# Table split through PSUM, moved step order, and a sample-interleaved DRAM layout for the last chunk of a DLRM tower

### Which function is being tuned?

```python
e = stack([tbl_f[ids[:, f]] for f in range(27)], axis=1)     # (2048, 27, 128)
x = einsum('bfd,bgd->bfg', e, e)
z = x[:, tril_i, tril_j]                                     # 351 pairs, k=-1
h = concatenate([z, dense_ctx], axis=1)                      # 367
h = maximum(h @ W_top1 + b_top1, 0)                          # 512
h = maximum(h @ W_top2 + b_top2, 0)                          # 256
y = h @ W_top3                                               # 1
```

### Which lines change?

The split of the tables takes one step more: ScalarE copies the high part into PSUM in pieces of four blocks, and VectorE subtracts it from there. In the steady order, layer 1 begins ahead of the products, the two halves of layer 2 and the turns alternate, and two products move behind the last turn; the one-hots made ahead move too. At the start the ids come in two pieces, and ScalarE's table is loaded sooner. In the last chunk an entry's four samples lie side by side in DRAM: a store writes pieces of 32 numbers, and one read brings all four samples of an entry, where four reads did. The first ReLU of the last chunk's tile 0, and half of that of tile 1, go to VectorE.

```diff
-STEPS = SELECTS + [("turn1", 0)] + PRODUCTS[0:4] + [("layer1", 0)] + PRODUCTS[4:6] + [
-         ("turn1", 1), ("layer1", 1)] + PRODUCTS[6:8] + [("turn1", 2), ("layer2", 0), ("turn1", 3), ("turn1", 4),
+STEPS = SELECTS + [("turn1", 0), ("layer1", 0)] + PRODUCTS[0:4] + [("turn1", 1), ("layer1", 1)] + PRODUCTS[4:6] + [
+         ("turn1", 2), ("layer2", 0), ("turn1", 3), ("layer2", 1), ("turn1", 4)] + PRODUCTS[6:8] + [
          ("layer3", 0)] + PRODUCTS[8:]
...
-LAST_BY_POOL = [[0, 4, 2], [0, 0, 4]]
-ONE_HOT_AFTER = {1: [0], 3: [1], 5: [2], 7: [3, 4, 5]}
+LAST_BY_POOL = [[0, 1, 2], [0, 0, 2]]
+ONE_HOT_AFTER = {0: [0, 1, 2], 3: [3, 4], 5: [5]}
...
-        z_last = [nc.dram_tensor(f"z_last{j}", (QUAD, NG1 * NG1, NQ_TILE), F32, kind="Internal").ap()
+        z_last = [nc.dram_tensor(f"z_last{j}", (NG1 * NG1, QUAD, NQ_TILE), F32, kind="Internal").ap()
...
+        def store_last(eng, j, s, done):
+            eng.dma_start(z_last[j][:, s].rearrange("(f g) u -> f g u", g=NG1), z_half[j][s:MS:QUAD, s]
+                          ).then_inc(done, 16)
+        def load_last_spans(eng, j, c, done):
+            r0, r1 = KPARTS[c]
+            spans = z_last[j][NF * r0:NF * r1].rearrange("(r e) s u -> r e (s u)", e=NF)[:, 0:SPAN]
+            eng.dma_start(packed_last[0:SPAN * (r1 - r0), c, j * TILE:(j + 1) * TILE], spans).then_inc(done, 16)
...
-            sp.dma_start(ids_all[:], ids_gathered).then_inc(ids_loaded, 16)
-            sp.dma_start(ids_first[:], ids_selected[:, 0:CHUNK]).then_inc(ids_first_loaded, 16)
+            sp.dma_start(ids_all[:, 0:TILES * NG], ids_gathered[:, 0:TILES * NG]).then_inc(ids_begun, 16)
...
-                load_rest(sp, packed_last, cols, z_last[j], last_ready[j][REST])
-                for s in range(QUAD):
-                    load_spans(sp, packed_last, j * TILE, z_last[j], 0, s, last_ready[j][0])
+                load_last_spans(sp, j, 0, last_ready[j][0])
+                load_last_rest(sp, j, 0, last_ready[j][REST])
...
+            def copy_hi(i):
+                act.wait_ge(hi_made, i + 1)
+                for at, (table, first, n) in enumerate(LO_PIECES):
+                    if table == i:
+                        at_least(act, lo_made, at - LO_RING + 1)
+                        rows = slice(BLOCK_AT[i] + first, BLOCK_AT[i] + first + n)
+                        copy(ps_hi[at % LO_RING][0:RP, 0:n * DIM],
+                             table_hi[:, rows, :].rearrange("p b d -> p (b d)").bitcast(F32)).then_inc(hi_copied, 1)
...
-            act.wait_ge(ids_loaded, 16)
-            act.wait_ge(ids_narrowed, 1)
-            act.dma_start(ids16.rearrange("i (k s) -> (i k) s", s=CHUNK), ids_narrow[:]).then_inc(ids16_stored, 16)
+            act.dma_start(ids_all[:, TILES * NG:], ids_gathered[:, TILES * NG:]).then_inc(ids_loaded, 16)
+            act.wait_ge(ident_made, 1)
+            copy(h1[0:1, 0, 0:1], ident[0:1, 0:1])
...
+            def last_relu1(j):
+                for n in range(N1) if j == 0 else range(1, N1, 2):
+                    dve.wait_ge(l1_made, 2 * (CHUNKS - 1) + (N1 if j == 0 else N1 + n + 1))
+                    dve.tensor_scalar(h1[:, n, j * TILE:(j + 1) * TILE], ps_last1[j][n],
+                                      b1_sb[:, n:n + 1], 0.0, ALU.add, ALU.max).then_inc(last_h1_by_dve, 1)
...
-                rows = slice(BLOCK_AT[i], BLOCK_AT[i] + BLOCKS[i])
-                dve.wait_ge(hi_made, i + 1)
-                dve.tensor_tensor(table_lo[:, rows, :].rearrange("p b d -> p (b d)"), raw_table(i),
-                                  table_hi[:, rows, :].rearrange("p b d -> p (b d)").bitcast(F32),
-                                  ALU.subtract).then_inc(lo_made, 1)
+                for at, (table, first, n) in enumerate(LO_PIECES):
+                    if table == i:
+                        dve.wait_ge(hi_copied, at + 1)
+                        rows = slice(BLOCK_AT[i] + first, BLOCK_AT[i] + first + n)
+                        dve.tensor_tensor(table_lo[:, rows, :].rearrange("p b d -> p (b d)"),
+                                          table_raw[:, rows, :].rearrange("p b d -> p (b d)"),
+                                          ps_hi[at % LO_RING][0:RP, 0:n * DIM], ALU.subtract).then_inc(lo_made, 1)
```

More of the change, by code:

```diff
@@ L50 @@
 RAW_AHEAD = 4
+LO_BLOCKS = 4
+LO_PIECES = [(i, b, min(LO_BLOCKS, n - b)) for i, n in enumerate(BLOCKS) for b in range(0, n, LO_BLOCKS)]
+LO_RING = 4
+LO_AHEAD = 2
 RP_PARTS = [(0, 112), (112, RP)]
@@ L79 @@
          for c, ((r0, r1), (d0, d1)) in enumerate(zip(KPARTS, DENSE_ROWS))]
+READS_LAST = [1 + (d1 > d0) + 3 * (c == REST) for c, (d0, d1) in enumerate(DENSE_ROWS)]
 READS = [QUAD + (d1 > d0) + 3 * (c == REST) for c, (d0, d1) in enumerate(DENSE_ROWS)]
@@ L92, in sets_through, with lo_through @@
     return sum(t <= i for t, _, _ in SETS)
+def lo_through(i):
+    return sum(t <= i for t, _, _ in LO_PIECES)
 PRODUCTS = [("product", n) for n in range(BANKS)]
@@ L199, in dlrm_program @@
         assert 2 * CHUNK == 512 and 2 * len(ps_ids) >= N_SELECTED
+        ps_hi = ps_ids[:LO_RING]
+        assert LO_BLOCKS * DIM <= 512
         ps_last1 = [[ps_t[:, n, :] for n in range(N1)],
@@ L206, in dlrm_program @@
         assert all(ROWS[f] < 2 ** 15 for f in SELECTED)
+        ids_begun = sem("ids_begun")
         ids_loaded = sem("ids_loaded")
@@ L223, in dlrm_program @@
         hi_made = sem("hi_made")
+        hi_copied = sem("hi_copied")
         lo_made = sem("lo_made")
@@ L244, in dlrm_program @@
         h1_made = sem("h1_made")
+        last_h1_by_dve = sem("last_h1_by_dve")
         l2_made = sem("l2_made")
@@ L262, in store_z, with load_last_rest @@
             eng.dma_start(to[s].rearrange("(f g) u -> f g u", g=NG1), of[s:MS:QUAD, s]).then_inc(done, 16)
+        def store_last(eng, j, s, done):
[5 more added lines that the diff above has]
+            eng.dma_start(packed_last[0:SPAN * (r1 - r0), c, j * TILE:(j + 1) * TILE], spans).then_inc(done, 16)
+        def load_last_rest(eng, j, part, done):
+            at = KROWS[REST] - N_REST
+            flat = z_last[j].rearrange("a s u -> a (s u)")
+            cols = slice(j * TILE, (j + 1) * TILE)
+            if part == 0:
+                eng.dma_start(packed_last[at:at + SPAN, REST, cols], flat[SPAN:2 * SPAN]).then_inc(done, 16)
+            if part == 1:
+                last_column = flat[NG1:SPAN * NG1].rearrange("(f g) w -> f g w", g=NG1)[:, NG1 - 1]
+                eng.dma_start(packed_last[at + SPAN:at + N_REST - 1, REST, cols], last_column).then_inc(done, 16)
+            if part == 2:
+                eng.dma_start(packed_last[at + N_REST - 1:at + N_REST, REST, cols], flat[NG1 * NG1 - 1:NG1 * NG1]
+                              ).then_inc(done, 16)
         def load_dense(eng, to, cols, at, c, done):
@@ L330, in _ @@
                 sp.wait_ge(z_by_dve, BANKS // 2 * last + BANKS_TILE // 2 * (j + 1))
-                store_z(sp, z_last[j], z_half[j], 0, z_last_stored[j])
-                store_z(sp, z_last[j], z_half[j], 1, z_last_stored[j])
+                store_last(sp, j, 0, z_last_stored[j])
+                store_last(sp, j, 1, z_last_stored[j])
                 sp.wait_ge(z_last_stored[j], 16 * (2 + j))
                 sp.wait_ge(z_last_by_pool[j], 16 * (2 - j))
-                load_rest(sp, packed_last, cols, z_last[j], last_ready[j][REST])
-                for s in range(QUAD):
-                    load_spans(sp, packed_last, j * TILE, z_last[j], 0, s, last_ready[j][0])
+                load_last_spans(sp, j, 0, last_ready[j][0])
+                load_last_rest(sp, j, 0, last_ready[j][REST])
                 if j == 0:
-                    load_spans(sp, packed_last, j * TILE, z_last[j], REST, 0, last_ready[j][REST])
-                    load_spans(sp, packed_last, j * TILE, z_last[j], REST, 1, last_ready[j][REST])
+                    load_last_rest(sp, j, 1, last_ready[j][REST])
             sp.wait_ge(y_made, 1 + CHUNKS - 1 + TILES)
@@ L358, in gather @@
                         if is_first(k):
-                            pool.wait_ge(ids_loaded, 16)
+                            pool.wait_ge(ids_begun, 16)
                             ids = ids_all[:, j * NG:(j + 1) * NG]
@@ L378, in _ @@
                 if j == 0:
-                    store_z(pool, z_last[j], z_half[j], 2, z_last_by_pool[j])
-                store_z(pool, z_last[j], z_half[j], 3, z_last_by_pool[j])
+                    store_last(pool, j, 2, z_last_by_pool[j])
+                store_last(pool, j, 3, z_last_by_pool[j])
                 pool.wait_ge(z_last_stored[j], 16 * (2 + j))
@@ L383, in _ @@
                 if j == 0:
[L384 to L387, removed]
+                    load_last_spans(pool, j, 1, last_by_pool[j][1])
+                load_last_spans(pool, j, REST, last_by_pool[j][REST])
+                load_last_rest(pool, j, 2, last_by_pool[j][REST])
         @block.tensor
@@ L397, in select @@
                 if is_first(k):
-                    pe.wait_ge(lo_made, i + 1)
```

(55 more changed lines are left out.)

### What does the profiler show before the change?

One profiled execution on the slowest core, in us unless ns is written; L12 is line 12 of the kernel. 1 busy time (PEld: TensorE's weight loads), 2 busy tenths in 40 slices (PEclk: granted clock), 3 DMA queues, 4 the chain that ended last, 5 costly groups with the idle time before them and its releaser, 6 DMA issues.

```text
span 404.6 us, 8290 instructions
## 1 busy us (share of the span) xinstructions
PE 364.9 (90%) x2993; PEld 350.4 (87%) x2993; DVE 235.4 (58%) x248; ACT 137.2 (34%) x337; POOL 288.2 (71%) x316
## 2 busy tenths in 40 slices
PE   2748589899999999999999999999999999999956
PEld 1748588899898999999899989999899989999845
DVE  5998157935579353945578364945587455921301
ACT  5533232323333233423333332434233433323311
POOL 5887777777777777777777777777777777776320
PEclk9986989999999999999999999999999999999979
DMA  7993222532244421532144322432144223322120
GB/s 213 261 244 101 69 67 72 147 91 73 54 120 100 98 54 52 154 96 74 54 121 105 92 54 77 136 96 70 53 125 121 72 54 99 98 69 61 38 52 1
DMA packets 35544, 38.32 MB, mean 95 GB/s; under 512 B 19454, under 2 KB 28533, under 8 KB 35530
## 3 DMA queue, kind: packets, MB, share of 16 engines
q0 software_dynamic: 9632, 19.29, 18.1%
q1 hardware_dynamic: 16787, 14.45, 13.4%
q10 hardware_dynamic: 9111, 4.39, 4.9%
HBM read 32.51 MB, written 5.58 MB: 94 GB/s over the span
## 4 chain that ended last, share of the span: by engine, by line
PE 67%; POOL 19%; issue 7%; DMA 4%; ACT 1%; ACTq 1%; DVE 0%; POOLq 0%; SPq 0%
POOL gathered L366 19%; PE ps_g L435 18%; PE ps_s L405 13%; PE ps_s L407 13%; PE ps_m L447 8%; PE ps_t L417 6%; PE ps_m L455 5%; DMA gathered<-tbl_dram,ids_now 3%; PE ps_s L497 1%; PE ps_m L463 1%; ACT feats L563 1%; ACTq L275 1%; DMA ids_all<-ids_gathered_dram 1%; DMA z_last<-z 1%; PE ps_g L484 1%
## 5 line engine op out<-in xcount | busy, mean ns | idle before, releaser
L366 POOL DMA_INDIRECT gathered<-tbl_dram,ids_now x252 | 237.8, 944 | 76.8 <-issue 75.0
L685 DVE TENSOR_TENSOR one_hot<-ids_rep,ps_r 125x1280 fp32r<-125x1280 int16 (+1 forms) x144 | 179.4, 1302 | 8.8 <-PE ps_s L407 5.8
L405 PE MATMUL ps_s<-one_hot,table_hi 125*128 125x256 f32 x624 | 156.3, 291 | 5.0 <-DVE table_lo L750 4.2
L407 PE MATMUL ps_s<-one_hot,table_lo 125*128 125x256 f32 x624 | 151.8, 283 | 0.0
L405 PEld LDWEIGHTS ps_s<-one_hot,table_hi 125*128 125x128 f32 x624 | 120.4, 193 | 5.6 <-issue 4.5
L407 PEld LDWEIGHTS ps_s<-one_hot,table_lo 125*128 125x128 f32 x624 | 120.6, 193 | 0.0
L558 DVE COPY z<-ps_g 104x416 f32<-104x416 f32 x64 | 37.7, 590 | 123.7 <-PE ps_g L435 123.6
L435 PE MATMUL ps_g<-feats 128*104 128x104 f32 x1024 | 101.1, 258 | 2.7 <-ACT feats L563 1.8
L435 PEld LDWEIGHTS ps_g<-feats 128*104 128x104 f32 x1024 | 98.7, 174 | 5.6 <-issue 2.8
L563 ACT ACTIVATE feats<-ps_s 128x256 f32<-128x256 f32 x72 | 27.7, 384 | 106.5 <-PE ps_s L407 106.5
L417 PE MATMUL ps_t<-ident,gathered 128*128 128x128 f32 x288 | 46.2, 279 | 19.4 <-DMA gathered<-tbl_dram,ids_all 11.9
(11 more groups left out here) (46 smaller groups left out, 81.1 us busy)
## 6 DMA issues: line engine op xcount, KB each, us to landing
z_dram<-z SPq DMA_DIRECT2D x28, 169.0 KB
ids_rep<-ids ACTq DMA_DIRECT2D x21, 192.0 KB, 4.6
gathered<-tbl_dram,ids_now POOLq DMA_INDIRECT x252, 2.5
table_raw<-tbl_dram SPq DMA_DIRECT2D x6, 448.0 KB
table_raw<-tbl_dram SPq DMA_DIRECT2D x3, 560.0 KB
packed<-z_dram SPq DMA_DIRECT2D x56, 29.2 KB
packed<-z_dram SPq DMA_DIRECT2D x28, 22.8 KB
gathered<-tbl_dram,ids_all POOLq DMA_INDIRECT x36, 7.3
```

The costliest lines, as they stand in the source:

```text
L366: pool.indirect_dma_start(gathered[:, j, s, :], None, tables[GATHERED[s]], bass.IndirectOffsetOnAxis(ids[:, s:s + 1], 0),).then_inc(rows_g ...
L405: pe.matmul(ps_s[:, i % 2, 0:CHUNK], table_hi[:, rows, :], picks, start=(first + b == 0), stop=False)
L407: mm = pe.matmul(ps_s[:, i % 2, 0:CHUNK], table_lo[:, rows, :], picks, start=False, stop=(first + b == BLOCKS[i] - 1))
L685: dve.tensor_tensor(one_hot[:, at % SET_RING, 0:n * CHUNK].rearrange("p (b s) -> p b s", b=n), ids_rep[0:RP, i, :].unsqueeze(1).broadcast_ ...
```

### What were the times without the change?

| what | value |
|---|---|
| time, median of 3 runs | 409.51 us (408.02 to 410.27) |
| profiled execution: its own time, its span | 406.54 us, 404.6 us |
| mean granted TensorE clock | 0.975 |
| TensorE busy | 364.9 us (90%) |
| GpSimd busy | 288.2 us (71%) |
| gathers: chunk 0 and 1 to 7 | 36 and 252; median 7.3 and 2.5 us from issue to landing |
| first gather begins | 4.42 us |
| TensorE waits for gathered rows of chunk 0, of later chunks | 11.9 us in 5, 2.5 us in 2 |
| last copy of products to `z` ends | 384.36 us |

### Faster or slower?

The edit saved 3.4% of the run time.

The changed kernel takes 395.39 us, median of four runs (393.96 to 396.24), against 409.47 us (408.02 to 410.27) for the kernel before: a ratio of 0.9656, 95% interval 0.9617 to 0.9696, so 14.1 us less. The profiled execution took 395.50 us, with a span of 393.3 us; the one of before had taken 406.54 us and 404.6 us. The two traces therefore hold 11.3 us of the 14.1. The rest lies in the profiled execution of before, which was quicker than the median of its timed runs by 3 us.

A forecast was written before the change was run, and what follows sets the result against it. The prediction took GpSimd's back-to-back gathers to bound the kernel, with TensorE just behind. Its terms, 7 + 0.3 + 3 - 1.5 - 0.5, were put at about 8.5 us saved, giving 401 us, between 396.5 and 406.

The forecast's parts named there:

- the tail: End of the kernel, behind the last products: taken as even or a microsecond worse, entered in the sum as -0.5 us.
- the hold-ups of gathers in chunk 0: Chunk 0: gathers beside nine two-SBUF-operand subtractions take 1.85 us, not 0.94; the missing 7 us should go.
- the start: Start of the kernel: the smaller first piece of ids starts the gathers about 0.3 us sooner.
- That the gathers bound the kernel: Whole kernel: GpSimd's gathers run back to back from 4.42 to 370.83 us, and TensorE keeps just behind them.
- Its mechanism: Chunk 0: gathers are slow beside subtractions of two SBUF operands; with the high part in PSUM the 7 us excess goes.
- TensorE's distance behind the last gather: Last gather to last turn: TensorE, without its waits between neighbouring turns, trails the gathers less; 3 us in the sum.
- two products moved behind the last turn: Behind the last turn: the two products moved there give 1.5 us back.
- TensorE's wait for tile 0's rows: Last chunk: tile 0's rows, begun later, make TensorE wait about 4 us.
- the lower clock: Last chunk: the wait of about 4 us for tile 0's rows passes in part at TensorE's lower clock.
- The finer stores: Last chunk: each store writes 676 pieces of 128 bytes, estimated to land 3 us later.
- The feared other side: Tail: small writes land 8 to 10 us late for both tiles, TensorE idles and slows; 411 us, chance of slower 0.04.

### Why was the prediction too cautious?

The prediction was 401 us, 8.5 us below the median before, within 396.5 to 406; the time was 395.39 us, below that range. Its terms add up to 8.3 us, and the two traces differ by 11.3 us. Of the 3.0 us between, 0.9 lie ahead of TensorE's last turn (its transposition of the last gathered rows) and 2.1 in the tail, from the last copy of products to the end. Another 2.8 us of the measured 14.1 lie outside the traces.

**The main cause of the shorter time was named:** the hold-ups of gathers in chunk 0. GpSimd's 288 gathers run back to back, and TensorE's last turn can't come before the last of them. In chunk 0 nine gathers that started beside a subtraction of two SBUF operands were held up, for up to 1.85 us instead of 0.95. With the high part read from PSUM, in short pieces, none was, and the last gather ended 7.1 us sooner. The prediction had 7.3, by two misses that cancel: the run from first to last gather shrank by 6.3 us, from 366.41 to 360.13, where 7 had been reckoned, and the start came 0.84 us sooner, where 0.3 had been. With only the old split put back the changed kernel took 402.1 us, 6.7 of the 14.1 us; with only the new split put into the old kernel the time fell by 5.8 us. So this is the largest single part, not the whole.

**That the gathers bound the kernel was half right.** In the old kernel TensorE waits for gathered rows for the last time at 80 us. After that a chunk takes it 44.9 us on average, as long as 36 gathers, and it stays some 6 us behind them without waiting. The hold-ups cost time because they fell into chunk 0, where TensorE does wait for rows (11.9 us before, 6.3 after). With the new split alone the lead so won was kept to the last turn, 6.1 us sooner, though TensorE waited for no row after 51 us. It is the new step order that makes the gathers the bound to the end: TensorE took 43.6 us for a chunk without a wait, so it catches up with them, and it waited for rows in four later chunks, 5.1 us in all.

**Its mechanism was half told.** The prediction put the excess on the operand's place. That place does decide whether a gather is held: with one operand in PSUM none was, not even one that ran wholly beside a comparison of 1.48 us. How long it is held depends on the length of the subtraction: each of the 25 held gathers in three traces ended 0.81 to 0.83 us after the end of the subtraction beside which it began. With the pieces kept and only the operand back in SBUF the kernel took 397.9 us and the last gather ended 2.35 us later; with the whole-table subtraction of 1.22 us too, 402.1 us and 6.6 us later. So short pieces alone take off about two thirds. That the move to PSUM would have done it all without the pieces is likely by the comparisons, but was not run.

**TensorE's distance behind the last gather** was reckoned to shrink by about 3 us, against 1.5 us for two products moved behind the last turn. It shrank by 4.0 us, and the products cost 1.5 us. The moved products are part of the 4.0 themselves; the rest comes with the shorter chunk of the new order, in which one wait of 0.7 us per chunk for turned features no longer occurs. How much is due to these waits and how much to the new places of layers 1 and 2 was not separated. With the old order alone the kernel took 399.0 us, 3.65 us more, while the gathers ended 0.6 us sooner.

**The step that failed is the tail,** taken "as even, or a microsecond worse". From the last copy of products to the end it fell from 20.24 to 18.64 us, 1.6 us better. Two terms of it were wrong. TensorE's wait for tile 0's rows was to be about 4 us: it was 2.4. And the lower clock was counted behind this new wait, but put at nothing behind the old one, which went: before, TensorE paused 5.0 us for the ReLU, and the 16 matmuls of layer 2 behind the pause took 3.75 us at a granted clock of 0.52; after, the pause is 0.5 us and they took 2.06 us at 1.00. Layer 2 of tile 0 begins no sooner behind the last copy than before (7.29 us against 7.09), since TensorE's waits fell from 5.0 to 3.0 us, but layer 1 of that tile now runs behind a wait and took 4.94 us instead of 2.86. Layer 2 alone gives the 1.7 us.

The finer stores, for which 3 us had been estimated, were nearer: the reads that wait for them were issued 1.7 us later in tile 0 and 2.0 us later in tile 1 than with the old layout in the same kernel.

**What the parts of the tail are worth** came out larger when one was undone in the new kernel: 400.5 us with the old layout, whose reads keep tile 1's stores waiting on the same queue (378.97 against 375.91 us), and 400.2 us with tile 0's ReLU back behind ScalarE's DMA issues, though one of its four runs took 395.9. In both TensorE also ran at less than its full clock behind the longer wait. These prices overlap with each other and can't be added: the old split, the old order, the old layout and that ReLU, each undone alone, come to 20.3 us, more than the 14.1 us that the change gives.

**The base was a lucky execution.** The sum was taken from a trace whose own execution took 406.54 us, less than any of the 18 timed runs on record, and subtracted from a median of 409.51 us. The two traces differ by 11.3 us, the medians by 14.1; nothing in the traced execution could show the rest. What makes the timed runs of the old kernel longer is not settled. Their granted clock goes with the time: of 14 later runs, the four at 0.979 or above took 406.96 to 408.26 us, the six at 0.971 or below 408.95 to 411.12. But the traced execution had 0.975, and four timed ones at 0.975 took 406.89 to 410.61. The trace of the old kernel with the new split, which has the same tail, suggests one place: there the stretch from layer 1 of tile 1 to the end took 10.1 us at a granted clock of 0.82, where the traced execution of the old kernel had 8.2 us at 1.00. No slower run of the old kernel itself was traced, so this stays a guess.

The feared other side, many small writes landing 8 to 10 us late, did not come: they cost about 2 us.

The Trainium skill, "SBUF — State Buffer", section "Who interferes with whom", states that a VectorE instruction with two SBUF inputs contends with a GpSimd instruction that reads SBUF, and calls what they share an exclusive lock. The traces agree, if a gather, whose ids lie in SBUF, counts as such a reader: up to 1.85 us beside the long subtraction, about 1.3 beside the short ones from SBUF, 0.95 beside those that read PSUM.

### What carries over to other kernels?

Where TensorE waits for a chain of GpSimd gathers, look at each gather that takes longer than its neighbours and at what VectorE does beside it; cutting VectorE's instruction into pieces gave 4.2 us here, and moving one operand to PSUM 2.5 more, in this order. Ask also how long TensorE keeps waiting for that chain: here the old order stopped doing so at 80 us. A wait of 2 to 5 us ahead of TensorE's last layers cost twice here, once as the wait and once as the lower clock behind it, so price both, in the old kernel as in the new. When a sum is drawn from one trace, set that execution's own time against the median first: here 3 us of the gain lay between them.

### What did the runs show of the hardware?

A gather on GpSimd had a period of 1.25 us (0.95 and 0.30 of issue) over 288 in a row, 360.13 us for all. One that was held by a subtraction of two SBUF operands had begun 0.08 us or more behind it, and ended 0.81 to 0.83 us after it did, in all of 25 cases; one that began 0.03 us ahead of such a subtraction took 0.95 us. After a pause of 5.0 us TensorE's granted clock was 0.52 over the next 4.5 us, in one trace back at 1.00 for layer 1 of tile 1, and in another, with the same code in the tail and a pause of 5.09 us, still low there, with 1.63 us against 0.91 for the same six matmuls.

The same numbers of the last chunk moved as pieces of 128 bytes into DRAM and of 512 bytes out of it beat long pieces in and 128 bytes out (395.4 us against 400.5), since one read of 0.74 us of issue stands for four of 0.73 to 0.82: tile 0's reads held the sync queue for 1.7 us instead of 6.2. The Trainium skill, "DMA: Bandwidth & Descriptors", section "Specifications", asks for at least 512 bytes per transfer for line rate. The finer stores did land later here: tile 0's reads were issued 5.42 us after the first store instead of 3.73, which was less than the issue they saved.
